# One expert-layer kernel: four of the first unit's weight loads asked for earlier, and routing results kept in two homes

**Profile.** One profiled execution on the slowest core, in us unless ns is written; L12 is line 12 of the kernel. 1 busy time (PEld: TensorE's weight loads), 2 busy tenths in 40 slices (PEclk: granted clock), 3 DMA queues, 4 the chain that ended last, 5 costly groups with the idle time before them and its releaser, 6 DMA issues.

```text
span 489.8 us, 11483 instructions
## 1 busy us (share of the span) xinstructions
PE 462.4 (94%) x3921; PEld 393.6 (80%) x3921; DVE 361.6 (74%) x707; ACT 308.8 (63%) x877; POOL 181.4 (37%) x220
## 2 busy tenths in 40 slices
PE   6987999999999989698999999999999999999994
PEld 6866888877788757487888888989888988889893
DVE  3767586767856887376778878788787877887873
ACT  1668767877767777153666656666665756666660
POOL 7157224743376376443423213322141222321121
PEclk9999999999999999799999999999999999999998
DMA  8620301320042039526667777868877797777651
GB/s 230 192 70 18 83 5 36 102 86 19 25 126 56 5 111 207 148 58 156 174 204 251 222 251 198 267 208 262 245 225 218 223 288 224 246 223 252 187 184 33
DMA packets 60184, 77.37 MB, mean 158 GB/s; under 512 B 6450, under 2 KB 41872, under 8 KB 60144
## 3 DMA queue, kind: packets, MB, share of 16 engines
q1 hardware_dynamic: 54320, 66.92, 46.1%
q0 software_dynamic: 5824, 9.93, 7.1%
HBM read 67.49 MB, written 10.21 MB: 159 GB/s over the span
## 4 chain that ended last, share of the span: by engine, by line
PE 64%; DVE 11%; ACT 9%; DMA 8%; issue 5%; SPq 1%; POOL 1%; DVEq 0%; ACTq 0%; POOLq 0%
PE bank L1880 10%; PE bank L1881 9%; PE bank L1882 9%; PE gate_banks L2135 7%; PE up_banks L2135 7%; ACT pr L844 4%; DMA staging<-in_L_ffn_up_w 3%; PE gate_banks L2137 3%; PE bank L1989 3%; PE up_banks L2137 3%; PE gate_banks L1976 2%; PE bank L1999 2%; DVE wq_lo L1127 2%; DMA x_rows<-scale 2%; DMA staging<-in_L_xattn_Wq 2%
## 5 line engine op out<-in xcount | busy, mean ns | idle before, releaser
L1127 DVE TENSOR_TENSOR gu_lo<-staging,gu_hi 128x1024 fp32r<-128x1024 f32 x64 | 78.2, 1223 | 17.1 <-ACT gu_hi L797 17.0
L502 POOL TENSOR_TENSOR pn<-pr,inv 100x400 f32<-100x400 f32 x64 | 54.4, 854 | 81.1 <-DVE inv L1378 76.7
L2135 PE MATMUL gate_banks<-x_hl,gu_hi 128*128 128x432 f32 x256 | 81.6, 373 | 0.7 <-DVE x_hl L1127 0.7
L2135 PE MATMUL up_banks<-x_hl,gu_hi 128*128 128x432 f32 x256 | 81.2, 372 | 0.0
L797 ACT ACTIVATE gu_hi<-staging 128x1024 fp32r<-128x1024 f32 x64 | 67.4, 1054 | 7.9 <-DMA staging<-in_L_ffn_gate_w 7.1
L2137 PE MATMUL gate_banks<-x_hl,gu_lo 128*128 128x216 f32 x256 | 67.3, 263 | 0.0
L2137 PE MATMUL up_banks<-x_hl,gu_lo 128*128 128x216 f32 x256 | 67.2, 262 | 0.0
L797 ACT ACTIVATE wkv_hi<-qT 128x432 fp32r<-128x432 f32 x32 | 18.1, 566 | 69.2 <-DVE qT L1436 69.2
L2135 PEld LDWEIGHTS gate_banks<-x_hl,gu_hi 128*128 128x128 f32 x256 | 48.1, 188 | 5.2 <-issue 0.9
L1880 PE MATMUL bank<-wq_hi,wkv_hi 128*108 128x512 f32 x128 | 51.1, 399 | 1.2 <-DVE wkv_lo L1127 0.7
L1882 PE MATMUL bank<-wq_hi,wkv_lo 128*108 128x512 f32 x128 | 50.4, 393 | 0.0
(11 more groups left out here) (298 smaller groups left out, 1107.7 us busy)
## 6 DMA issues: line engine op xcount, KB each, us to landing
staging<-in_L_ffn_gate_w SPq DMA_DIRECT2D x32, 512.0 KB, 5.9
staging<-in_L_ffn_up_w SPq DMA_DIRECT2D x32, 512.0 KB, 7.2
staging<-in_L_ffn_down_w SPq DMA_DIRECT2D x32, 512.0 KB, 4.3
x_rows<-x SPq DMA_DIRECT2D x8, 800.0 KB
xr<-in_x SPq DMA_DIRECT2D x16, 200.0 KB
xt<-in_x SPq DMA_DIRECT2D x3, 768.0 KB
staging<-in_L_xattn_Wq SPq DMA_DIRECT2D x1, 1024.0 KB, 8.4
x<-in_L_xattn_Wout SPq DMA_DIRECT2D x1, 1024.0 KB, 11.3
```

The costliest lines, as they stand in the source:

```text
L502: nc.gpsimd.tensor_tensor(pn[0:S, (c * NT + n) % DEEP], pr[0:S, n % 2], inv[0:S, n % HP].unsqueeze(2).to_broadcast([S, HP, S]), ALU.mult). ...
L1127: return nc.vector.tensor_tensor(dst, src, hi.bitcast(F32), ALU.subtract)
L2135: nc.tensor.matmul(pair[:, m, 0:2 * CAP], gu_hi[:, s, w, k, r], x_hl[:, :, k, 0:CAP], start=k == 0, stop=False, skip_group_check=True)
```

**Old kernel.**

- time, median of 3 runs: 493.29 us (491.4 to 493.5)
- time of the profiled execution: 491.52 us
- its span in the trace: 489.8 us
- TensorE (PE) busy: 462.4 us, 94%
- VectorE (DVE) busy: 361.6 us, 74%
- ScalarE (ACT) busy: 308.8 us, 63%
- GpSimd (POOL) busy: 181.4 us, 37%
- chain that ended last: PE / DVE / ACT / DMA: 64% / 11% / 9% / 8%
- moved by DMA: 77.37 MB

**Computes.**

```python
def xattn(q, latent_kv, Wq, Wkv, Wout):          # 16 heads of 32, causal
    qp = q @ Wq.T
    k, v = jnp.split(latent_kv @ Wkv.T, 2, axis=-1)
    scores = jnp.where(causal, (qh @ khT) / sqrt(32), finfo.min)
    return (softmax(scores) @ vh).reshape(b, s, H) @ Wout.T

def ffn(x):
    route = sigmoid(x @ router_w)
    e = argmax(route, axis=1); p = max(route, axis=1)
    return p * ((silu(x @ gate_w[e]) * (x @ up_w[e])) @ down_w[e])

x = x + tanh(g_xattn) * xattn(layernorm(x), ctx, Wq, Wkv, Wout)
x = x + tanh(g_ffn) * ffn(layernorm(x))
```

**Change tried.** SyncE's program for chunk 2 is written out, and four weight loads (gate, up and down of step 0, gate of step 1) stand among chunk 2's residual loads instead of behind its stores; chunk 3's first three residual loads and chunk 2's stores follow them. Scales, slots and tokens get a third buffer: whole chunks alternate between buffers 0 and 1, and the parts of the last chunk use buffer 2. The semaphore on which GpSimd's transfers of a chunk count becomes two, one for even and one for odd chunks, so that VectorE waits for the chunk before the last one; the fills of the tables have a semaphore of their own.

```diff
-        scales = [sb(f"scale{i}", [P, CB, XW - H], F32) for i in range(2)]
-        slots = [sb(f"slot{i}", [P, CB], I32) for i in range(2)]
-        toks = [sb(f"tok{i}", [P, CB], I32) for i in range(2)]
+        scales = [sb(f"scale{i}", [P, CB, XW - H], F32) for i in range(3)]
+        slots = [sb(f"slot{i}", [P, CB], I32) for i in range(3)]
+        toks = [sb(f"tok{i}", [P, CB], I32) for i in range(3)]
...
-                self.scale, self.slot_i, self.tok_i = (b[stop - first < CB] for b in (scales, slots, toks))
+                self.homes = (0, 1) if self.count == CB else (2, 2)
...
+            def scale(self, c):
+                return scales[self.homes[c % 2]]
...
-        tok_scattered = Signal(sem("tok_scattered"), 16 * (CB + 1), 16 * 3)
+        tables_filled = sem("tables_filled")
+        tok_scattered = [Signal(sem(f"tok_scattered{i}"), 16 * (CB + 1)) for i in range(2)]
...
-            for c in range(NCH - 1):
-                rows_of_chunk(c)
...
+            for c in range(NCH - 2):
+                rows_of_chunk(c)
+            load_residual(NCH - 2, 2)
             sp.wait_ge(s_ready.sem, s_ready.after(NCH - 1, 0))
-            for w in range(3):
-                load_weights(0, 0, 0, w)
+            load_weights(0, 0, 0, 0)
+            load_weights(0, 0, 0, 1)
+            load_residual(NCH - 2, 3)
+            load_weights(0, 0, 0, 2)
             load_weights(0, 0, 1, 0)
+            store_x1(NCH - 2)
+            for i in range(2):
+                load_residual(NCH - 1, i)
+            store_x2(NCH - 2)
             load_residual(NCH - 1, 2)
             sp.wait_ge(s_ready.sem, s_ready.after(NCH, 0))
             for w in range(1, 3):
                 load_weights(0, 0, 1, w)
             load_residual(NCH - 1, 3)
-            sp.wait_ge(tok_scattered.sem, tok_scattered.after(NCH - 2, 16 * CB))
+            sp.wait_ge(tok_scattered[1].sem, tok_scattered[1].after(1, 0))
+            sp.wait_ge(tok_scattered[0].sem, tok_scattered[0].after(1, 16 * CB))
             sp.dma_start(idx_now[0:TR], token_table[0:CAP, :].rearrange("(p t) o -> p (t o)", p=TR)).then_inc(early_loaded, 16)
...
-            def scatter_row(part, i):
-                nc.gpsimd.indirect_dma_start(token_table, bass.IndirectOffsetOnAxis(ap=part.slot_i[0:S, i:i + 1], axis=0),
-                                             part.tok_i[0:S, i:i + 1], None).then_inc(tok_scattered.sem, 16)
+            def scatter_row(c, part, i):
+                nc.gpsimd.indirect_dma_start(token_table, bass.IndirectOffsetOnAxis(ap=part.slot_i(c)[0:S, i:i + 1], axis=0),
+                                             part.tok_i(c)[0:S, i:i + 1], None).then_inc(tok_scattered[c % 2].sem, 16)
...
-                    if part is whole:
-                        dve.wait_ge(tok_scattered.sem, tok_scattered.after(c, 0))
-                    add(nc.vector.tensor_scalar(part.scale[0:S, b], prob[0:S, b].unsqueeze(2).to_broadcast([S, n, XW - H]),
+                    if part is whole and c >= 2:
+                        dve.wait_ge(tok_scattered[c % 2].sem, tok_scattered[c % 2].after(c // 2, 0))
+                    add(nc.vector.tensor_scalar(part.scale(c)[0:S, b], prob[0:S, b].unsqueeze(2).to_broadcast([S, n, XW - H]),
                                                 tanh_f[0:S, 0:1], None, ALU.mult))
```

More of the change, by code:

```diff
@@ L258, in __init__, with slot_i, tok_i @@
                 self.rank = self.rank_from[first].rearrange("p (i e) -> p i e", e=E)
+            def scale(self, c):
+                return scales[self.homes[c % 2]]
+            def slot_i(self, c):
+                return slots[self.homes[c % 2]]
+            def tok_i(self, c):
+                return toks[self.homes[c % 2]]
         whole = Part(0, 0, CB, misc_b)
@@ L448, in _ @@
             load_residual(NCH - 1, 3)
-            sp.wait_ge(tok_scattered.sem, tok_scattered.after(NCH - 2, 16 * CB))
+            sp.wait_ge(tok_scattered[1].sem, tok_scattered[1].after(1, 0))
+            sp.wait_ge(tok_scattered[0].sem, tok_scattered[0].after(1, 16 * CB))
             sp.dma_start(idx_now[0:TR], token_table[0:CAP, :].rearrange("(p t) o -> p (t o)", p=TR)).then_inc(early_loaded, 16)
-            sp.dma_start(x1_rows[bass.ds((NCH - 2) * CT, CT), H:XW].rearrange("(i s) d -> s i d", s=S), whole.scale[0:S]
+            sp.dma_start(x1_rows[bass.ds((NCH - 2) * CT, CT), H:XW].rearrange("(i s) d -> s i d", s=S), whole.scale(NCH - 2)[0:S]
                          ).then_inc(scale_stored, 16)
@@ L534, in gather_early @@
                                                  bounds_check=T - CT - 1, oob_is_err=False).then_inc(early_gathered, 16)
-            def scatter_row(part, i):
-                nc.gpsimd.indirect_dma_start(token_table, bass.IndirectOffsetOnAxis(ap=part.slot_i[0:S, i:i + 1], axis=0),
-                                             part.tok_i[0:S, i:i + 1], None).then_inc(tok_scattered.sem, 16)
+            def scatter_row(c, part, i):
+                nc.gpsimd.indirect_dma_start(token_table, bass.IndirectOffsetOnAxis(ap=part.slot_i(c)[0:S, i:i + 1], axis=0),
+                                             part.tok_i(c)[0:S, i:i + 1], None).then_inc(tok_scattered[c % 2].sem, 16)
             def scatter_tokens(c, part):
                 if c == 0:
-                    pool.wait_ge(tok_scattered.sem, tok_scattered.after(0, 0))
+                    pool.wait_ge(tables_filled, 48)
                 pool.wait_ge(slots_done.sem, slots_done.after(c, part.number + 1))
@@ L546, in scatter_tokens @@
                 for i in range(part.first, part.stop):
-                    scatter_row(part, i)
+                    scatter_row(c, part, i)
             def scatter_token(c, part, i):
@@ L552, in scatter_token @@
                     pool.sem_inc(wait_passed, 1)
-                scatter_row(part, i)
+                scatter_row(c, part, i)
             def store_scale(c, part):
-                nc.gpsimd.dma_start(x1_rows[bass.ds(c * CT, CT), H:XW].rearrange("(i s) d -> s i d", s=S), part.scale[0:S]
-                                    ).then_inc(tok_scattered.sem, 16)
+                nc.gpsimd.dma_start(x1_rows[bass.ds(c * CT, CT), H:XW].rearrange("(i s) d -> s i d", s=S), part.scale(c)[0:S]
+                                    ).then_inc(tok_scattered[c % 2].sem, 16)
             def gather_tokens(u):
@@ L642, in _ @@
             pool.wait_ge(consts, CONSTS)
-            nc.gpsimd.dma_start(token_table.rearrange("(p n) o -> p (n o)", p=P), empty[:]).then_inc(tok_scattered.sem, 16)
-            nc.gpsimd.dma_start(unit_table[0:E, :], first_rows[:]).then_inc(tok_scattered.sem, 16)
-            nc.gpsimd.dma_start(unit_table[E:UNITS_MAX, :], first_rows[0:UNITS_MAX - E, :]).then_inc(tok_scattered.sem, 16)
+            nc.gpsimd.dma_start(token_table.rearrange("(p n) o -> p (n o)", p=P), empty[:]).then_inc(tables_filled, 16)
+            nc.gpsimd.dma_start(unit_table[0:E, :], first_rows[:]).then_inc(tables_filled, 16)
+            nc.gpsimd.dma_start(unit_table[E:UNITS_MAX, :], first_rows[0:UNITS_MAX - E, :]).then_inc(tables_filled, 16)
             root_first(0)
@@ L762, in _ @@
             scatter_tokens(NCH - 1, last_parts[1])
-            pool.wait_ge(tok_scattered.sem, tok_scattered.after(NCH, -32))
+            pool.wait_ge(tok_scattered[0].sem, tok_scattered[0].after(1, 16 * CB))
+            pool.wait_ge(tok_scattered[1].sem, tok_scattered[1].after(1, 16 * CB))
             pool.wait_ge(x2_stored.sem, x2_stored.after(NCH, 0))
@@ L772, in _ @@
             pool.wait_ge(x1_stored.sem, x1_stored.after(NCH, 0))
-            pool.wait_ge(tok_scattered.sem, tok_scattered.after(NCH, -16))
+            pool.wait_ge(tok_scattered[1].sem, tok_scattered[1].after(2, 0))
             pool.wait_ge(scale_stored, 16)
@@ L1228, in choose @@
                 elif k == 7:
-                    if part is whole:
-                        dve.wait_ge(tok_scattered.sem, tok_scattered.after(c, 0))
-                    add(nc.vector.tensor_scalar(part.scale[0:S, b], prob[0:S, b].unsqueeze(2).to_broadcast([S, n, XW - H]),
+                    if part is whole and c >= 2:
+                        dve.wait_ge(tok_scattered[c % 2].sem, tok_scattered[c % 2].after(c // 2, 0))
+                    add(nc.vector.tensor_scalar(part.scale(c)[0:S, b], prob[0:S, b].unsqueeze(2).to_broadcast([S, n, XW - H]),
                                                 tanh_f[0:S, 0:1], None, ALU.mult))
                 elif k == 8:
-                    add(nc.vector.tensor_copy(part.tok_i[0:S, b], tok_f[0:S, b]))
+                    add(nc.vector.tensor_copy(part.tok_i(c)[0:S, b], tok_f[0:S, b]))
                 else:
@@ L1250, in place @@
                 elif k == 3:
-                    add(nc.vector.tensor_copy(part.slot_i[0:S, b], slot_f[0:S, b]))
+                    add(nc.vector.tensor_copy(part.slot_i(c)[0:S, b], slot_f[0:S, b]))
                 elif k == 4:
@@ L1285, in choose_rows @@
                 if part.number == 0:
```

(2 more changed lines are left out.)

**Predicted.** The prediction took VectorE's wait for GpSimd's scale store to hold the other engines at the end of the attention. Wait 4.6 plus clock 2.2 made 6.8 us, less about 0.8, giving 487.3 us, range 484.6 to 491.0.

**Outcome.** New time over old: 0.9894, so faster.

The changed kernel took 486.27 us (median of 5, 484.34 to 494.92) against 493.03 us (median of 5): a ratio of 0.9894 with a 95% interval of 0.9855 to 0.9933, so about 5.2 us faster (0.0106 of 493). Measured again on two chips, the ratio was 0.993 (0.9895 to 0.9965) and 0.9901 (0.9858 to 0.9944). The changed kernel's executions spread wider than those of before (484.3 to 497.1 us against 489.6 to 496.65).

A forecast was written before the change was run, and what follows sets the result against it.

The forecast's parts named there:

- The term of the wait: End of the attention, 190 to 208 us: VectorE's 4.9 us wait at chunk 2's scale goes, counted as 4.6 us.
- three tenths: Part of the 4.9 us wait that comes back, because ScalarE's half of the same split would then end last.
- The term of the clock: Up to about 207 us, behind TensorE's gap: matmuls return from 0.43 to 0.23 us, worth about 2.2 us.
- the early loads: Weight loads moved ahead fall where the DMA has room; worth little by themselves, except for clearing the stretch from 190 us.
- residual loads and scatters: Adverse case: 2 MB of weights ahead delay residual sums and GpSimd's scatters beyond the wait; about 496 us; slower given 0.05.
- The deduction of 0.8 us for GpSimd's routing chain: Scatter, index load and gather gain only the wait's term and may end last, so about 0.8 us comes off.
- That the gain reaches the end: Expert units, bound by TensorE (busy 179.85 of 180.00 us), just start earlier, so the gain should reach the kernel's end.

**Why the prediction was right.**

**The main cause.** As far as the runs show it, the kernel is faster because VectorE no longer waits 4.9 us for the store of chunk 1's scale before it writes chunk 2's. With a second home the scale follows the choice of the expert at once, and TensorE's wait for VectorE's split of the attention output fell from 5.6 to 1.3 us in total. With the two homes alone and the loads in their old order, the wait was gone just the same while the DMA engines were 0.90 busy, and the stretch from chunk 3's first scores to the first expert matmul was 63.21 us instead of 69.77. With the loads' new order alone the wait stayed at 3.1 us and the kernel was no faster (ratio 0.9991, 0.9953 to 1.0029).

How much of the measured gain this wait is, the times do not show. With the two homes alone the ratio is 0.9957 (0.9925 to 0.999), but the mean of all twelve executions is 492.6 us against 492.8. All five traces of the whole change are of executions of 493 us or more, and in them the stretch is 68.40 to 71.69 us against 69.77. The clearest case is the kernel with the homes and only two of the four loads early (down of step 0, gate of step 1): in an execution of 487.53 us the stretch took 64.84 us, 4.93 less than before, which is 4.3 of wait and 2.2 of clock less 1.6 of added pause in `route`.

**The term of the wait: 4.6 us forecast, 4.3 measured.** The prediction took 4.9 us and gave three tenths back to ScalarE's half of the split; TensorE's wait fell by 5.6 - 1.3 = 4.3 us, in each of the nine traces with the homes.

**The term of the clock: 2.2 us forecast, and that on average, not each time.** Before, TensorE was busy for 1.46 of 6.00 us in the gap that VectorE's wait left, the granted clock fell to its lower level, and matmuls took 0.43 instead of 0.23 us for 5 us. The forecast was that without the gap this goes. With the homes alone it did: the granted clock is 1.00 in every window from 150 to 235 us, and 69.77 - 63.21 = 6.56 us saved against 4.3 + 2.2 = 6.5. In the five traces of the whole change a half-speed stretch came instead behind the pause in `route` at 161 to 164 us, at 208 to 218 us, or both. What brings the later one is open: with the homes alone TensorE was busy for 4.92 of 6.00 and 7.94 of 8.00 us there and the clock stayed at 1.00, and in the first trace of the change for 4.91 and 7.95 us and it fell. The mean granted clock says what is left on average: 0.9871 over the 35 executions of before and 0.9906 over all ten of the change on one chip, so an estimate of 490 us x 0.0035 = 1.7 us of TensorE's time at full clock taken back, over the whole execution and not in this stretch alone. The Trainium skill, "TensorE: Matmul & The Clock Gate", section "Part 1: The HAM clock gate", says that the watch on TensorE's activity runs free of the kernel's start, so that the same kernel shows different numbers of matmuls at the lower clock in different runs. The Trainium skill says so of a kernel's start. Here it is seen in mid-kernel: of two traces of the kernel with only the down and gate loads early, one has no half-speed stretch from 150 to 235 us and the other has three. That the cause is the same is not shown.

**The step that missed: the early loads.** The prediction held that the moved weights fall where the DMA has room and by themselves are worth little. The sum of the two effects is little, as the ratio of 0.9991 says, but it is a gain and a loss. With the loads moved alone the wait is 1.8 us shorter (3.1 us instead of 4.9), but the homes remove it anyway, and the two that are asked for near 157 us make TensorE pause for 1.65 to 3.58 us in `route`, where it paused for 0.36. The forecast named residual loads and scatters as what these transfers might delay; it was neither. Two changed kernels tie the pause to these loads: asked for at 174 us they left no pause, and with these two alone early it was there with 1.65 and 1.95 us, the latter in an execution of 487.53 us.

**The deduction of 0.8 us for GpSimd's routing chain was not needed.** With the homes alone the full 6.5 us reached the first expert matmul. It stood in for the pause that was not foreseen, and that was luck: 4.3 + 2.2 us less some 2.4 of pause (2.77 in one trace of the change, less the 0.36 of before) is 4.1 us, and the change measured 5.2, 3.4 and 4.9 us (ratios 0.9894, 0.993 and 0.9901), or 4.1, 2.3 and 1.7 us with every execution counted. The forecast was 6.0.

**That the gain reaches the end held in part.** The third to the seventh expert unit took 31.7 to 31.8 us each, before and with the homes alone, so they pass an earlier start on, as forecast. In the first trace of the whole change they did not: the same units took 31.8 to 33.5 us, ScalarE waited 13.5 us in all for gate and up loads (7.9 before), and from the first expert matmul to the end it took 266.6 us instead of 261.7 (262.6 to 264.1 in its other four traces). What slows them is open. The first unit does not pass everything on: with the homes alone it began 3.4 us earlier than before and took 1.4 us longer, with ScalarE waiting 3.8 us for gate and up loads up to 272 us where it had waited 2.0. That kernel's time shows 2.1 us (0.9957, 0.9925 to 0.999) of the 6.56 us that its one trace saved; 3.2 us of the rest went before the change acts, in the load of the first tokens, in that execution. Whether this is chance was not tried, and so it stays open whether the homes without the new order would be the faster kernel: the measured ratios do not say so.

**What to carry to other kernels.**

Where a small result is overwritten once per round, look at who waits for its old value to be stored: a 12.5 KB store held VectorE for 4.9 us and through it TensorE for 4.6, and a second buffer with its own semaphore ended that, though the DMA was as full as before. Asking for large loads earlier is not free even where the DMA is idle: look in the trace for engines that begin to pause for no listed reason while these loads are in flight. Where the clock falls after a gap, forecast its return as an average, and judge it over many executions by their mean clock.

**What the runs showed of the hardware.**

TensorE paused in `route` always at the same instruction, behind 21 of 32 matmuls, and the profile names no releaser ("issue"). The pause grew from 0.36 us or less to between 1.65 and 3.58 us when 1 MB of weights had been asked for some 4 us before. That it is TensorE's instructions arriving late fits the traced transfers. A packet of instructions on queue q8 starts at 159.4 us in the trace of before and at 161.4 us in the first one of the change, and TensorE goes on at 161.93 and at 163.74 us. In all nine traces with a pause, the short one of before included, it goes on 2.3 to 2.6 us after such a packet starts. Without the two loads in flight that packet starts 0.5 to 1.0 us after chunk 3's first score matmuls, with them 2.4 to 4.3 us after. The trace does not say which engine a packet is for, and no run moved these packets alone, so this ties the two together and does not prove it. The page of before counts the transfers that bring instructions:

```profile
q8 instruction: 23, 0.38, 0.3%
q14 instruction: 17, 0.14, 0.1%
```

The Trainium skill, "Runtime: NRT & Kernel Launch", section "Instruction fetch mechanics", says that an engine's instructions come in blocks of 16 KiB over a DMA queue of its own, at a cost that is mostly hidden. The trace agrees on the size for q8 (0.38 MB in 23 packets is 16.5 KB each; the packets of q14 are half as large). If the pause is such a block coming late, the cost was nearly hidden without the two loads in flight (0.36 us or less) and was not with them (1.65 to 3.58 us).
